# Second attention layer: the self weights are multiplied on ScalarE, head by head, in place of VectorE

## The edit

In the second layer VectorE no longer multiplies `mine` by the self weights. ScalarE does it in place with one activation per row and head: 4 x 4 = 16 activations of 128 partitions x 32 columns per group, each with its own scale per partition. The weights of group 0 come before ScalarE's loop, those of group n+1 between the root of group n and the normalization of group n-1. The first layer keeps VectorE's multiply.

```diff
                     v.wait_ge(xh_in[m % XR], 16 * (m // XR + 1))
-                    nc.vector.tensor_tensor(heads(mine), heads(mine), of_self.unsqueeze(3).to_broadcast([P, S, H, CH]), ALU.mult).then_inc(self_made, 1)
+                    if first_layer:
+                        nc.vector.tensor_tensor(heads(mine), heads(mine), of_self.unsqueeze(3).to_broadcast([P, S, H, CH]), ALU.mult).then_inc(self_made, 1)
                     v.wait_ge(self_made, m + 1)
                     nc.vector.tensor_tensor(got, got, mine, ALU.add).then_inc(gat_made, 1)
...
                 else:
+                    def weigh_own(m):
+                        act.wait_ge(xh_in[m % XR], 16 * (m // XR + 1))
+                        for j in range(S):
+                            for h in range(H):
+                                mine = xh[:, m % XR, j, h * CH:(h + 1) * CH]
+                                last = nc.scalar.activation(mine, mine, ACT.Copy, scale=net.pself[:, h, m * S + j:m * S + j + 1])
+                        last.then_inc(self_made, 1)
+                    act.wait_ge(step, value["inverses"])
+                    weigh_own(0)
                     for n in range(NG + 1):
                         m = n
                         if inside(m):
                             act.wait_ge(taken, m + 1)
                             nc.scalar.activation(std[:, m % MV, :, 0], stats[:, m % MV, :, 2], ACT.Sqrt, bias=net.eps[:, 0:1], scale=1.0 / D).then_inc(rooted, 1)
+                        if inside(n + 1):
+                            weigh_own(n + 1)
                         m = n - 1
                         if inside(m):
                             act.wait_ge(inverted, m + 1)
```

## The program it belongs to

```python
def gat_conv(x, src, dst, edge_attr, W, att_src, att_dst, W_edge, att_edge, bias):
    ...
    loop = jnp.arange(N)
    src_f = jnp.concatenate([src, loop])
    dst_f = jnp.concatenate([dst, loop])
    ...
    p = jnp.exp(alpha - jax.lax.stop_gradient(m)[dst_f])
    s = jax.ops.segment_sum(p, dst_f, num_segments=N)
    alpha = p / (s[dst_f] + 1e-16)
    out = jax.ops.segment_sum(xh[src_f] * alpha[..., None], dst_f, num_segments=N)
    return out.reshape(N, H * C) + bias
...
h = gat_conv(x, src, dst, edge_attr, W1, ...)
h = jax.nn.relu(h)
out = gat_conv(h, src, dst, edge_attr, W2, ...)
```

## Baseline

| what | value |
|---|---|
| median of 3 runs (lowest, highest) | 7014.18 us (7013.1, 7020.09) |
| the profiled execution's own time | 7016.41 us |
| its span in the trace | 7014.7 us |
| VectorE (DVE) busy over the span | 3740.6 us, 53% |
| ScalarE (ACT) busy over the span | 2903.3 us, 41% |
| the weighting of own rows (L2036), both layers | 98 of 128x512, median 684 ns |
| the same, second layer | 2506.0 to 2832.2 us |
| window 2650 to 2700 us: DVE busy, ACT busy | 47.06 us, 16.31 us of 50 |
| the same window: share of the DMA engines, traffic | 0.74, 227 GB/s |

### Profiler output for the unedited kernel

The page is one execution under the profiler, slowest core; times in us unless marked ns, Lnnn a source line. Parts: engine busy times, 40 slices in busy tenths (PEclk is TensorE's granted clock), DMA queues, the critical chain, the costliest instruction groups (busy, mean ns, idle before and its releaser), DMA issues. The chain is left out here.

```text
span 7014.7 us, 68786 instructions
## 1 busy us (share of the span) xinstructions
PE 3461.2 (49%) x17371; PEld 2430.1 (35%) x17371; DVE 3740.6 (53%) x10157; ACT 2903.3 (41%) x6936; POOL 3602.0 (51%) x3651
## 2 busy tenths in 40 slices
PE   0626776521640000267565666787578872333333
PEld 0415554521530000134333334555445542322222
DVE  7366665332736239577676775555346553444322
ACT  1936665210300013266565665767457661222100
POOL 1636665547063750443443445666466517565766
PEclk9758887665875555589898887999789986666555
DMA  2214554421621137333343434555234436555332
GB/s 65 85 56 160 175 165 152 125 74 27 191 54 26 37 86 224 108 100 94 90 102 85 99 92 156 174 171 174 84 100 132 126 109 198 188 162 157 109 107 92
DMA packets 512323, 826.15 MB, mean 118 GB/s; under 512 B 108999, under 2 KB 193843, under 8 KB 510796
## 3 DMA queue, kind: packets, MB, share of 16 engines
q1 hardware_dynamic: 396011, 628.75, 26.7%
q0 software_dynamic: 115936, 193.21, 12.1%
HBM read 382.24 MB, written 451.23 MB: 119 GB/s over the span
## 5 line engine op out<-in xcount | busy, mean ns | idle before, releaser
L2994 POOL DMA_INDIRECT gcn_ring<-GT,gcn_index x588 | 588.0, 1000 | 260.9 <-issue 171.0
L1513 POOL DMA_INDIRECT light_ring<-C,light_s_u x392 | 373.9, 954 | 452.9 <-DVE light_acc L1556 334.4
L482 POOL DMA_INDIRECT J<-packed,sort_place x392 | 394.1, 1005 | 125.3 <-issue 125.3
L3095 DVE SCALAR_TENSOR_TENSOR gcn_acc<-gcn_acc,cont,gcn_ring 128x128 f32<-128x128 f32 x588 | 203.6, 346 | 394.4 <-DMA gcn_ring<-GT,gcn_index 157.5
L3177 PE MATMUL gcn_psA<-ident,gcn_h 128*128 128x128 f32 x588 | 130.9, 363 | 481.0 <-issue 264.7
L3144 ACT ACTIVATE gcn_hT<-gcn_psA 128x512 f32<-128x512 f32 x147 | 88.7, 604 | 636.0 <-issue 229.1
L1407 PE MATMUL tail_psT<-ident,tail_h 128*128 128x128 f32 x784 | 142.0, 310 | 410.7 <-ACT tail_h L1358 341.0
L1358 ACT ACTIVATE tail_h<-tail_x,tail_nmr,tail_std 128x128 f32<-128x128 f32 x784 | 320.7, 483 | 6.2 <-issue 6.2
L2247 POOL DMA_INDIRECT out<-source_x,source_own_u x196 | 193.7, 988 | 241.2 <-DVE source_x L2327 192.3
L473 POOL DMA_INDIRECT got_s<-TAB,src_u x196 | 196.3, 1001 | 196.8 <-POOLq L1610 93.3
L1407 PEld LDWEIGHTS tail_psT<-ident,tail_h 128*128 128x128 f32 x784 | 100.0, 156 | 553.2 <-ACT tail_h L1358 433.6
(11 more groups left out here) (635 smaller groups left out, 12719.0 us busy)
## 6 DMA issues: line engine op xcount, KB each, us to landing
T<-front_t SPq DMA_DIRECT2D x196, 272.0 KB
C<-light_acc SPq DMA_DIRECT2D x147, 256.0 KB
source_c<-C SPq DMA_DIRECT2D x147, 256.0 KB
GT<-source_r SPq DMA_DIRECT2D x147, 256.0 KB
gcn_own<-GT SPq DMA_DIRECT2D x147, 256.0 KB
RC<-gcn_own SPq DMA_DIRECT2D x147, 256.0 KB
front_x<-in_x SPq DMA_DIRECT2D x98, 256.0 KB
XHX<-front_x SPq DMA_DIRECT2D x98, 256.0 KB
```

The costliest lines, as they stand in the source:

```text
L482: nc.gpsimd.indirect_dma_start(out=table, out_offset=bass.IndirectOffsetOnAxis(ap=index[:, c:c + 1], axis=0), in_=rows[:, c, :], in_offset ...
L1513: nc.gpsimd.indirect_dma_start(out=ring[:, n % RING, j, :], out_offset=None, in_=tables[h], in_offset=bass.IndirectOffsetOnAxis(ap=index[: ...
L2994: nc.gpsimd.indirect_dma_start(out=ring[:, n % RING, j, :], out_offset=None, in_=net.GT[i], in_offset=bass.IndirectOffsetOnAxis(ap=index[: ...
L3095: nc.vector.scalar_tensor_tensor(out=acc[:, n % 2, j, :], in0=before, scalar=net.cont[:, c:c + 1], in1=ring[:, n % RING, j, :], op0=ALU.mu ...
```

## Measured

New time over old: 1.0049, so close to no change.

The kernel with the change took 7051.75 us (median of 17 runs), the kernel before 7017.59 us beside it (17 runs). The ratio is 1.0049, 95% interval 1.003 to 1.0067: about 34 us slower, 21 to 47 us by the interval.

A forecast was written before the change was run, and what follows sets the result against it. VectorE bounds the steady rounds at 5.95 us; with the change a loop through ScalarE and VectorE of about 7.5 us would. 39 rounds, each about 1.55 us longer, cost 60 us, giving 7074 us, range 7038 to 7110.

The forecast's parts named there:

- The lower bound: Second attention layer: the range's low end, 7038 us, from 0.25 us an activation and a loop of 6.7 us.
- The groups before the steady stretch wait mostly for transfers, and the added work hides there.: Second attention layer before 2600 us: groups ahead of the 39 steady ones wait mostly for transfers, so added work hides.
- 0.30 us for each activation of 128x32: ScalarE's weighting in the second layer: about 0.30 us per activation, an estimate, 4.8 us for the sixteen.
- The loop from root to weights to addition to the next root: Steady rounds, ScalarE and VectorE in turn: 0.28 + 4.8 + 0.1 + 2.32 us, about 7.5 us a round.
- VectorE's own need without the multiply: Steady rounds: without the weighting, 0.68 us plus a gap, VectorE would need about 5.25 us a round.
- 39 rounds at 1.55 us, 60 us: Second layer from 2600 us to its end: each of 39 rounds grows by about 1.55 us, costing 60 us.
- The way to the other side: Narrow activations overlap far more: at 0.16 us each, loop 5.25 us, time 6987 us; chance of over 0.2% faster 0.04.

## Review

### Why the prediction was right, and where it was wrong

The forecast was slower, 7074 us with a range of 7038 to 7110 us; 7051.75 us was measured beside 7017.59 us for the kernel before. Direction and range held, but the sum, 60 us, was nearly twice the 34 us measured, and it was made of the wrong parts: that the time fell in the range is in good part luck. (The lower bound doesn't follow from its own terms either: a loop of 6.7 us for 39 rounds gives 7043 us, not 7038.)

**The main cause.** About two thirds of the loss comes from the first dozen of the layer's 49 groups, whose rounds run beside GpSimd's 196 indirect scatters. There ScalarE and VectorE start one instruction per 1.4 us in the mean, however short it is. The change puts 21 instructions on ScalarE in each round where VectorE had had the most, 13; the round grew from 18.2 to 29.4 us, that is from 13 to 21 times 1.4 us, and this part of the layer from 221.7 to 242.4 us. It grew by no more than that because the scatters take some 260 us either way: in the slow stretch 9 groups are done in place of 12, and the three that are left cost 6.14 us each afterwards. With the first twelve groups put back on VectorE the layer lost 11.0 us in place of 32, and the kernel 7 us (-3 to +18). With the scatters moved behind the layer's rows the slow rounds were gone, 6.14 us from the first on. With four activations a group in place of sixteen (which gives three of four heads another head's weight) such a round took 16.8 us, 12 times 1.4, and the kernel was 29 us faster than before.

**"The groups before the steady stretch wait mostly for transfers, and the added work hides there."** This is the step that failed, and it hid the largest term. The idle times there were named after DMAs in the profile, and the whole windows looked starved (VectorE busy 15 us of 50). But between two instructions of VectorE there lay the same 1.05 us again and again, put down to "issue" or to VectorE's own instruction before. Steps that equal don't look like transfers, and with the scatters moved behind the layer's rows the same loads were there and rounds took 6.14 us from the start. The forecast took a mean over that stretch as room to hide in, while what was scarce was the number of instructions, and the change adds sixteen a group.

**0.30 us for each activation of 128x32.** Mis-sized: it is 0.21 us, 3.48 us for sixteen where 4.8 us were forecast. The estimate took the pitch of 0.39 us of four activations that also add a bias from a tile and have 128 columns, and took off only the difference between two lengths read in copies out of PSUM (277 against 195 ns). With the scale alone and 128 columns four took 1.26 us in the kernel with four activations, one of them 386 ns, so one started every (1.26 - 0.386) / 3 = 0.29 us. From there to 0.21 us is the 0.08 us forecast for the width. What was wrong was the row that it was taken off: the other 0.10 us lies between the normalizing activation (Relu, scale and bias from a tile) and the copy with a scale alone. The bias is the likely cause, but no run changed it by itself.

**The loop from root to weights to addition to the next root.** Right in kind and in the other terms: forecast 0.28 + 4.8 + 0.1 + 2.32 us, measured 0.20 + 3.48 + 0.14 + 2.31 = 6.13 us, and rounds of 6.14 us. That a loop and not an engine's load set the pace was shown by taking the weights one group earlier: the same work, rounds of 5.35 us, and VectorE's wait for the weights gone (43.3 us over 41 additions with the change, 0.0 over 39 then). VectorE's own need without the multiply, forecast at 5.25 us, measured 5.22 us in the kernel with four activations.

**39 rounds at 1.55 us, 60 us.** With the real pitch a steady round lost 0.195 us, 6.6 us over 34 rounds. There were not 39 rounds at the steady pace either: from group 12 to group 46 there are 34, and the count of 39 took in the last slow rounds and the last two. The forecast left out the end of the pipeline: the last two rounds have no sums of source rows, and VectorE alone did them in 3.79 us each, but the loop through ScalarE doesn't know that and kept 6.14 us, 4.7 us more. Together 11 us. Had only the pitch been right, the forecast would have been some 7023 us (39 rounds at 0.23 us over 7014), below its own range. The mis-sized term made up for most of the missing one.

**The way to the other side.** It was to need 0.16 us an activation. The steady loop did come within 0.2 us of the old pace at 0.21 us, so the size of this risk was real. For the steady rounds alone, better order was enough (5.35 us), yet the whole kernel stayed level with before (ratio 1.0001), as the early rounds gave the gain back (20.5 us won in the steady rounds, 17.5 us lost in the early ones).

### What to carry to other kernels

Cut a pipeline into stretches by what else runs beside it, and for each stretch ask for the count of instructions as well as for busy time: where starts on one engine lie at equal distances far longer than the instructions, the price of work there is its number of instructions. One wide instruction split into sixteen narrow ones costs 0.2 us a round in one stretch and 11 us in the other. Then ask what ends the stretch. Where it ends with something else's work (here the scatters, some 260 us), the loss is not the longer round times the rounds, but the rounds that no longer fit in, at the price that they have afterwards. When work moves to an idle engine, write down the chain through both engines before looking at their loads, and move the hand-over one group earlier if the chain is longer than either load.

### What the runs showed of the hardware

Beside indirect scatters of GpSimd, issued some 1.28 us apart, the engines advanced by one instruction per 1.4 us in the mean, whether these had semaphores to wait for or not, with bursts of five to seven activations at full pace (0.21 us apart on ScalarE) after a wait. The rounds fit this to a per cent in six kernels: 13 instructions on VectorE 18.2 us (two kernels), 12 on VectorE 16.8 us, 21 on ScalarE 29.4 us (three kernels).

The pace outlasts the scatters. In the kernel before, the last one was issued at 2592.14 us, and the load behind them, which waits until all have landed, at 2594.69 us. The steps of 1.4 us went on for some 20 us with nothing more on GpSimd:

```profile
2592.14 1.09 POOL L482 DMA_INDIRECT J<-packed,sort_place  x1 [0.30 <-issue]
...
2594.69 0.58 POOL L1658 DMA_DIRECT2D packed<-J  x1 [1.46 <-DMA J<-packed,sort_place]
...
2612.12 0.35 DVE L2025 SCALAR_TENSOR_TENSOR gat_rows<-gat_rows,cont 128x128 f32<-128x128 f32 x1 [1.05 <-DVE gat_rows L2025]
2613.52 0.35 DVE L2025 SCALAR_TENSOR_TENSOR gat_rows<-gat_rows,cont 128x128 f32<-128x128 f32 x1 [1.05 <-DVE gat_rows L2025]
```

So "while scatters are issued" is not the exact condition. The first layer of the kernel before shows the same on TensorE, whose weight loads and matmuls take turns 1.40 us apart beside its own scatters:

```profile
1690.07 0.29 PEld L2183 LDWEIGHTS gat_psS<-w_W,gat_max 128*128 128x128 f32 x1 [3.20 <-issue]
...
1691.47 0.17 PE L2183 MATMUL gat_psS<-w_W,gat_max 128*128 128x8 f32 x1 [2.63 <-issue]
...
1692.87 0.29 PEld L2183 LDWEIGHTS gat_psS<-w_W,gat_max 128*128 128x128 f32 x1 [2.51 <-issue]
```

Beside indirect gathers the kernel before shows both. From 600 to 700 us GpSimd issues 64 gathers, and VectorE has 207 instructions, ScalarE 191 and TensorE 382 matmuls: no such pace. From 2101.33 to 2108.88 us VectorE has 30 instructions beside gathers, but from 2109.70 to 2134.90 us only 24, with steps of 0.7, 1.4 and 2.1 us:

```profile
2101.33:2108.88 7.55, 0.00 (x0) 0.00 (x0) 7.41 (x30) 0.00 (x0) 5.72 (x7) 0.50 0.25 55
2109.70:2134.90 25.20, 0.00 (x0) 0.00 (x0) 7.04 (x24) 0.00 (x0) 15.49 (x17) 0.50 0.22 47
```

The Trainium skill, page "Advanced Engine Details and Errata", section "Engine Queue Depths", gives ScalarE and VectorE of this chip a queue of 8 instructions. The trace agrees as far as it goes: after an idle time of 10.82 us the root and seven activations ran at full pace (2474.41 to 2476.20 us), eight in all, and then the 1.4 us steps began; other bursts were shorter by one or two. That suggests that instructions already queued run freely and that reading new ones is slowed; this was not tested. What slows them, and why it follows the scatters by some 20 us and touches only some of the gathers, stays open.
